# High products ahead of low ones, an earlier first weight, and a reordered start in a fused Macaron block

## The diff under test

1. Products are issued with all matmuls that use the high half of the stationary or moving x (or h, y) first, for all tiles of the contraction, then those with its low half. The wait for the low half stands between the two. This holds for gate and up, down, z, the channels and dt of the Mamba input, the projection of y, and the MLP's second product. The turn that stood after the first third of a gate-up product now stands after its high part. The first gate-up product also has the weights' low half in a group of its own, behind its wait.
2. y is turned into the bank `yx` rather than `tr`, and the next chunk's turn of xs into `tr` waits for `dtx`, not for y's low half.
3. The halo columns of the convolution are computed from the bank in one operation, with the bias added on GpSimd.
4. The first weight piece is loaded ahead of the first x, the first tiles' stages stand behind the first weight's magnitude, and the low halves of the first weight behind the magnitude of the third.
5. Idle turns ahead of the first x turn go from 12 to 18, ahead of the first gate-up from 6 to 14.

```diff
+        def high2(pe, out, w_hi, m_hi, m_lo, start, shared=False):
+            pe.matmul(out, w_hi, m_hi, start=start, stop=False, skip_group_check=shared)
+            return pe.matmul(out, w_hi, m_lo, start=False, stop=False, skip_group_check=shared)
+        def low1(pe, out, w_lo, m_hi, stop, shared=False):
+            return pe.matmul(out, w_lo, m_hi, start=False, stop=stop, skip_group_check=shared)
...
         def load_quantized(sp):
             for j, (src, part, at) in enumerate(jobs):
-                if j in (0, 3):
+                if j in (1, 3):
                     load_x(sp, j // 3)
...
-        def gate_up(pe, k, a, between=None):
+        def gate_up(pe, k, a, between=None, x_lows=0, w_lows=0):
             par, b = k % 2, min(a + BANK, 2 * F)
+            out = gu[par][:, a:b]
+            if w_lows:
+                for t in range(KD):
+                    pe.matmul(out, f_xT_hi[:, par, tile(t)], gu_hi[:, t, a:b], start=t == 0, stop=False)
+                pe.wait_ge(w_lo_ready, w_lows)
+                for t in range(KD):
+                    pe.matmul(out, f_xT_hi[:, par, tile(t)], gu_lo[:, t, a:b], start=False, stop=False)
+            else:
+                for t in range(KD):
+                    high2(pe, out, f_xT_hi[:, par, tile(t)], gu_hi[:, t, a:b], gu_lo[:, t, a:b], t == 0)
+            if between:
+                between()
+            if x_lows:
+                pe.wait_ge(xlo_ready, x_lows)
             for t in range(KD):
-                m = matmul3(...)
-                if t == 0 and between:
-                    between()
+                m = low1(pe, out, f_xT_lo[:, par, tile(t)], gu_hi[:, t, a:b], t == KD - 1)
...
-            keep_going(pe, hT_ps, 12)
+            keep_going(pe, hT_ps, 18)
             pe.wait_ge(xq_ready, 1)
...
-                keep_going(pe, gu[0], 6)
-                pe.wait_ge(xlo_ready, 1)
-                pe.wait_ge(w_lo_ready, 4)
+                keep_going(pe, gu[0], 14)
+                gate_up(pe, 0, 0, x_lows=1, w_lows=4)
...
-        def down_pe(pe, to, turned_h, first_t, end_t):
+        def down_pe(pe, to, turned_h, first_t, end_t, lows):
             hi, lo = turned_h
             for t in range(first_t, end_t):
-                m = matmul3(...)
+                high2(pe, to, hi[:, t, :], dn_hi[:, t, :], dn_lo[:, t, :], t == 0)
+            pe.wait_ge(hlo_ready, lows)
+            for t in range(first_t, end_t):
+                m = low1(pe, to, lo[:, t, :], dn_hi[:, t, :], t == KF - 1)
...
-                    dve.wait_ge(halo_chain, 4)
-                dve.tensor_tensor(xs_own[:, ct, 0:TAPS - 1], xs_own[:, ct, 0:TAPS - 1], halo_sum[:, ct, :], ALU.add)\
+                    dve.wait_ge(halo_chain, 5)
+                dve.scalar_tensor_tensor(xs_own[:, ct, 0:TAPS - 1], bank[:, 0:TAPS - 1], taps[:, ct, TAPS - 1:TAPS],
+                                         halo_sum[:, ct, :], ALU.mult, ALU.add).then_inc(halo_added, 1)
...
+            pool.tensor_tensor(halo_sum[:, :, :], halo_sum[:, :, :], spread(cbias[:, :], TAPS - 1), ALU.add).then_inc(halo_chain, 1)
...
-            pe.wait_ge(ylo_ready, ch)
+            pe.wait_ge(dtx_ready, ch)
             for ct in range(DT):
                 m = pe.transpose(tr[:, tile(ct)], xs_own[:, ct, tile(ch)], ident[:, :])
...
             pe.wait_ge(yg_ready, ch + 1)
-            pe.wait_ge(dtx_ready, ch + 1)
+            pe.wait_ge(yx_used, ch + 1)
             for k in range(DT):
-                m = pe.transpose(tr[:, tile(k)], yg[:, tile(k)], ident[:, :])
+                m = pe.transpose(yx[:, tile(k)], yg[:, tile(k)], ident[:, :])
...
+            pe.wait_ge(yhi_ready, ch + 1)
+            for k in range(DT):
+                high2(pe, yi[:, 0:D], yT_hi[:, k, :], out_hi[:, k, :], out_lo[:, k, :], k == 0)
             pe.wait_ge(ylo_ready, ch + 1)
             for k in range(DT):
-                m = matmul3(...)
+                m = low1(pe, yi[:, 0:D], yT_lo[:, k, :], out_hi[:, k, :], k == DT - 1)
...
-        PLAN = [("first_ffn", -4), ("amax", 0), ("inverse", 0), ("normal", 0), ("magnitude", 0), ("amax", 1), ("inverse", 1),
-                ("first_ffn", -3), ("codes", 0), ("normal", 1), ("magnitude", 1), ("amax", 2), ("inverse", 2),
-                ("turn_weights", 0), ("codes", 1), ("rest_weights", 0),
-                ("first_ffn", -2, {6: [("normal", 2)]}), ("magnitude", 2), ("turn_first_x",), ("turn_weights", 1), ("amax", 3),
+        PLAN = [("amax", 0), ("inverse", 0), ("normal", 0), ("magnitude", 0), ("first_ffn", -4), ("first_ffn", -3),
+                ("amax", 1), ("inverse", 1), ("codes", 0), ("normal", 1), ("magnitude", 1), ("amax", 2), ("inverse", 2),
+                ("turn_weights", 0), ("codes", 1),
+                ("first_ffn", -2, {6: [("normal", 2)]}), ("magnitude", 2), ("rest_weights", 0), ("turn_first_x",), ("turn_weights", 1), ("amax", 3),
```

More of the change, by code:

```diff
@@ L815, in ffn_act @@
             others(5)
-        def gate_up(pe, k, a, between=None):
+        def gate_up(pe, k, a, between=None, x_lows=0, w_lows=0):
             par, b = k % 2, min(a + BANK, 2 * F)
+            out = gu[par][:, a:b]
[12 more added lines that the diff above has]
+                pe.wait_ge(xlo_ready, x_lows)
             for t in range(KD):
-                m = matmul3(pe, gu[par][:, a:b], f_xT_hi[:, par, tile(t)], f_xT_lo[:, par, tile(t)],
-                            gu_hi[:, t, a:b], gu_lo[:, t, a:b], t == 0, t == KD - 1)
-                if t == 0 and between:
-                    between()
+                m = low1(pe, out, f_xT_lo[:, par, tile(t)], gu_hi[:, t, a:b], t == KD - 1)
             return m
         def first_x_turn_pe(pe):
-            keep_going(pe, hT_ps, 12)
+            keep_going(pe, hT_ps, 18)
             pe.wait_ge(xq_ready, 1)
@@ L837, in first_gate_up_pe @@
             if a == 0:
-                keep_going(pe, gu[0], 6)
-                pe.wait_ge(xlo_ready, 1)
-                pe.wait_ge(w_lo_ready, 4)
+                keep_going(pe, gu[0], 14)
+                gate_up(pe, 0, 0, x_lows=1, w_lows=4)
             else:
                 pe.wait_ge(w_lo_ready, 6)
-            gate_up(pe, 0, a, None if a == 0 else lambda: rest_weights_pe(pe, 3))
+                gate_up(pe, 0, a, lambda: rest_weights_pe(pe, 3))
         def last_gate_up_pe(pe, a):
             if a == 0:
-                pe.wait_ge(xlo_ready, LAST + 1)
                 pe.wait_ge(gu_used, LAST - 1)
@@ L851, in last_gate_up_pe @@
                 pe.wait_ge(h_chain, 2 * (LAST - 2) + 1)
-            m = gate_up(pe, LAST, a)
+            m = gate_up(pe, LAST, a, x_lows=LAST + 1 if a == 0 else 0)
             if a == 2 * BANK:
                 m.then_inc(gu_ready, 1)
-        def down_pe(pe, to, turned_h, first_t, end_t):
+        def down_pe(pe, to, turned_h, first_t, end_t, lows):
             hi, lo = turned_h
             for t in range(first_t, end_t):
-                m = matmul3(pe, to, hi[:, t, :], lo[:, t, :], dn_hi[:, t, :], dn_lo[:, t, :], t == 0, t == KF - 1)
+                high2(pe, to, hi[:, t, :], dn_hi[:, t, :], dn_lo[:, t, :], t == 0)
+            pe.wait_ge(hlo_ready, lows)
+            for t in range(first_t, end_t):
+                m = low1(pe, to, lo[:, t, :], dn_hi[:, t, :], t == KF - 1)
             return m
@@ L904, in h_down_pe @@
             if part == 1:
-                pe.wait_ge(hlo_ready, 2 * i + 2)
-                down_pe(pe, down_banks[i % 2], h_turned[i % 2], HA, KF).then_inc(down_ready, 1)
+                down_pe(pe, down_banks[i % 2], h_turned[i % 2], HA, KF, 2 * i + 2).then_inc(down_ready, 1)
                 return
@@ L913, in h_down_pe @@
                 pe.wait_ge(gu_used, LAST + (i - TILES))
-            pe.wait_ge(hlo_ready, 2 * i + 1)
-            down_pe(pe, down_banks[i % 2], h_turned[i % 2], 0, HA)
+            down_pe(pe, down_banks[i % 2], h_turned[i % 2], 0, HA, 2 * i + 1)
         def residual_dve(dve, i, bank):
@@ L936, in down @@
             def down(first_t, end_t):
-                return down_pe(pe, down_ps, (hT_hi, hT_lo), first_t, end_t)
+                return down_pe(pe, down_ps, (hT_hi, hT_lo), first_t, end_t, 2 * i + (1 if end_t <= HA else 2))
             if is_k and k > 0:
-                pe.wait_ge(xlo_ready, k + 1)
                 if before(k - 2):
@@ L948, in ffn_pe @@
                     pe.wait_ge(w_codes_ready, J)
-                gate_up(pe, k, 0)
+                gate_up(pe, k, 0, x_lows=k + 1)
             others(1)
@@ L1180, in use_bank, with by_token, by_channel @@
             return used_bank(g, n)
-        def by_token(pe, g, bank, to, t, cols):
+        def by_token(pe, g, bank, to, t, cols, turned):
+            pe.wait_ge(m_xhi_ready, turned)
             for kt in range(KD):
-                m = matmul3(pe, bank[:, to], m_xT_hi[g][:, kt, tile(t)], m_xT_lo[g][:, kt, tile(t)], in_hi[:, kt, cols],
-                            in_lo[:, kt, cols], kt == 0, kt == KD - 1)
```

(50 more changed lines are left out.)

## The computation

```python
def fp4_linear(x, w):                      # both sides in blocks of 16, E2M1 grid
    return jnp.einsum('bsk,nk->bsn', fp4_quant_dequant(x), fp4_quant_dequant(w))

def ffn(x):                                # H, I = 256, 704
    h = jax.nn.silu(fp4_linear(x, w_gate)) * fp4_linear(x, w_up)
    return fp4_linear(h, w_down)

def mamba2(x):                             # D_INNER 512, D_STATE 64, 8 heads, 4 taps
    zxbcdt = jnp.einsum('bld,ed->ble', x, in_proj_w)
    ...
    xBC = sum((conv_w[:, k] * xp[:, k:k + L, :] for k in range(4))) + conv_b
    ...                                    # silu, scan over tokens, + D * xs
    y = y * _silu(z)
    y = y * lax.rsqrt(jnp.mean(y * y, -1, keepdims=True) + EPS) * norm_w
    return jnp.einsum('ble,de->bld', y, out_proj_w)

x = x + 0.5 * ffn(layernorm(x))
x1 = layernorm(x)
x1 = x1 + mamba2(layernorm1(x1))
x1 = x1 + mlp(layernorm2(x1))              # 256 -> 1024 -> 256, exact gelu
x = x + x1
x = x + 0.5 * ffn(layernorm(x))
```

## The kernel as it stood

| what | value |
|---|---|
| median of 3 runs | 248.51 us (247.23 to 249.38) |
| profiled execution | 247.56 us |
| its span, slowest core | 245.8 us (cores 243.5 to 245.8) |
| PE busy | 208.4 us, 85% |
| DVE busy | 186.3 us, 76% |
| ACT busy | 158.6 us, 64% |
| POOL busy | 143.1 us, 58% |
| chain that ended last | PE 56%, DVE 18%, ACT 12%, POOL 6%, issue 4%, DMA 2% |

### Profiler output for the unedited kernel

How to read it: one execution, slowest core, us unless ns; L and a number is a source line. 1 busy time by engine, 2 the same in 40 slices (tenths; PEclk the granted TensorE clock), 3 DMA queues, 4 the chain that set the end, 5 groups by cost and what they waited for, 6 DMA issues and landing times.

```text
span 245.8 us, 3787 instructions; the slowest of 8 cores (243.5 to 245.8 us)
## 1 busy us (share of the span) xinstructions
PE 208.4 (85%) x1239; PEld 167.5 (68%) x1239; DVE 186.3 (76%) x408; ACT 158.6 (64%) x344; POOL 143.1 (58%) x209
## 2 busy tenths in 40 slices
PE   0037699989999998999898899999998997899884
PEld 0025577778888887877575446756798996687874
DVE  1898977978988777676979886677857467899851
ACT  2348689757897778779768688473374557445651
POOL 3087867965976864694787566763615023527630
PEclk9999679999999999999999999999999999999999
DMA  6999400000000000000000000000000000000011
GB/s 142 285 327 315 101 0 3 3 0 0 3 0 0 4 0 0 3 1 0 0 3 0 21 0 1 3 1 0 4 0 0 3 0 0 0 4 0 0 44 44
DMA packets 8051, 8.08 MB, mean 33 GB/s; under 512 B 2592, under 2 KB 7200, under 8 KB 8032
## 3 DMA queue, kind: packets, MB, share of 16 engines
q1 hardware_dynamic: 8032, 7.84, 11.1%
HBM read 7.19 MB, written 0.52 MB: 31 GB/s over the span
## 4 chain that ended last, share of the span: by engine, by line
PE 56%; DVE 18%; ACT 12%; POOL 6%; issue 4%; DMA 2%; SPq 0%; DVEq 0%; POOLq 0%; ACTq 0%
PE gu L309 9%; PE gu L311 8%; PE gu L310 8%; PE hT_ps L316 4%; PE hT_ps L1559 3%; PE xd L309 3%; PE xd L311 2%; DMA w<-in_L_ffn_w_gate 2%; PE xd L310 2%; PE hT_ps L326 2%; DVE xs_own L1271 2%; PE gu L316 2%; PE gu L1549 2%; ACT h_room L703 1%; PE gu L326 1%
## 5 line engine op out<-in xcount | busy, mean ns | idle before, releaser
L309 PE MATMUL gu<-gu_hi,f_xT_hi 128*128 128x512 f32 (+1 forms) x72 | 29.1, 404 | 3.1 <-ACT f_xT_lo L711 2.1
L310 PE MATMUL gu<-gu_lo,f_xT_hi 128*128 128x512 f32 (+1 forms) x72 | 27.5, 382 | 0.0
L311 PE MATMUL gu<-gu_hi,f_xT_lo 128*128 128x512 f32 (+1 forms) x72 | 27.5, 382 | 0.0
L584 POOL TENSOR_TENSOR hq<-h_magic,h_room 128x704 f32<-128x704 bf16 (+1 forms) x12 | 18.0, 1501 | 13.9 <-DVE h_room L686 13.9
L570 POOL TENSOR_TENSOR xq<-x_magic,f_xn 128x256 f32<-128x256 bf16 x12 | 8.6, 720 | 20.3 <-DVE f_xn L676 20.2
L316 PE MATMUL gu<-ident,wq 128*128 128x128 f32 x24 | 5.1, 352 | 16.3 <-POOL wq L452 16.3
L309 PE MATMUL xd<-dn_hi,hT_hi 128*128 128x256 f32 x60 | 18.1, 302 | 0.7 <-ACT hT_lo L899 0.6
L309 PEld LDWEIGHTS gu<-gu_hi,f_xT_hi 128*128 128x128 f32 x72 | 13.8, 192 | 5.3 <-ACT f_xT_lo L711 2.4
L311 PE MATMUL xd<-dn_hi,hT_lo 128*128 128x256 f32 x60 | 16.9, 281 | 0.0
L310 PE MATMUL xd<-dn_lo,hT_hi 128*128 128x256 f32 x60 | 16.8, 280 | 0.0
L587 POOL TENSOR_TENSOR hq<-hq,scale 128x704 f32<-128x704 f32 (+1 forms) x12 | 16.1, 1346 | 0.9
(11 more groups left out here) (360 smaller groups left out, 773.6 us busy)
## 6 DMA issues: line engine op xcount, KB each, us to landing
in_raw<-in_L_attn_in_proj_w SPq DMA_DIRECT2D x1, 1160.0 KB, 10.0
X<-in_L_attn_x SPq DMA_DIRECT2D x4, 256.0 KB, 7.7
fc_raw<-in_L_attn_fc_w SPq DMA_DIRECT2D x1, 1024.0 KB, 13.9
pj_raw<-in_L_attn_proj_w SPq DMA_DIRECT2D x1, 1024.0 KB, 15.2
w<-in_L_ffn_w_down SPq DMA_DIRECT2D x2, 352.0 KB, 7.6
out_raw<-in_L_attn_out_proj_w SPq DMA_DIRECT2D x1, 512.0 KB, 11.7
out_x<-X SPq DMA_DIRECT2D x4, 128.0 KB, 1.7
w<-in_L_ffn_w_gate SPq DMA_DIRECT2D x1, 384.0 KB, 5.9
```

The lines of the kernel that those rows point to most:

```text
L309: pe.matmul(out, w_hi, m_hi, start=start, stop=False, skip_group_check=shared)
L310: pe.matmul(out, w_hi, m_lo, start=False, stop=False, skip_group_check=shared)
L311: return pe.matmul(out, w_lo, m_hi, start=False, stop=stop, skip_group_check=shared)
L584: pool.tensor_tensor(hq[:, odd, cols], h_magic[:, odd, cols], h[:, odd, cols], ALU.subtract)\
```

## Measured

Change in run time: -2.7%.

The changed kernel takes 242.25 us (241.05 to 242.63) against 248.65 us before on the same chip. The ratio is 0.9733, with a 95% interval of 0.9669 to 0.9797, so it is faster by about 6.4 us. The ratio leaves out the execution of 242.63 us, in which one die of the chip was slower, so it is not quite the quotient of the two medians. The profiled execution took 241.05 us, with a span of 239.3 us.

The account below looks back on a forecast made before the run. The prediction took a chain of waits through load, quantizer and TensorE as the limit up to 51 us, then mostly TensorE. Terms summed to minus 5.0 us, minus 3.7 after losses, giving 244.8 us, range 241.0 to 248.3.

Parts of the forecast that it names:

- The first weight ahead of x: Load at the start: gains at least 0.49 us of issue, at most 2.4 us of x's bytes; 1.2 us taken.
- The high part of the first gate product ahead of x's low half: First gate product: its high part can run before the low half that ended at 27.31 us; minus 1.2 us.
- A low half of 1.03 us ahead of z: Chain of waits at 116.89 us: the low half's 1.03 us is partly hidden, so 0.7 us is gained.
- The turns between chunks: Three turns: x turn skips the 0.70 us wait at 153.11, VectorE and projection still wait; 0.4 us each, 1.2 in all.
- The end, 0.61 us twice: End of the kernel: waits of 0.61 us for low halves, twice, partly hidden; 0.9 us gained.
- The halo columns in one operation: Halo of the convolution: keeps its length on VectorE, with one more GpSimd sum; plus 0.2 us.
- A quarter lost to other engines: Whole kernel: about a quarter of the summed minus 5.0 us is lost to engines ending next, leaving minus 3.7.
- The other side: a longer stretch at the low clock: TensorE's 28 to 37 us stretch at granted 0.69 lengthens by nine, adding about 3 us; second tile delayed: 250.5 us.

## Afterwards

### Why the prediction was right or wrong

I forecast 244.8 us, with a range of 241.0 to 248.3, and faster; 242.25 us lies inside, 2.5 us lower than the likeliest case. The main cause of the outcome is that TensorE no longer waits for low halves of its operands before products that need only high halves. With the product order alone the last start on the eight cores came 3.7 us sooner on average (242.05 to 238.37 us) of the 6.1 us of the whole change, and the kernel took 244.78 us against 247.46. The largest piece, 1.7 us, is at the end: with only the down products back in their old order the last part took 9.1 us again instead of 7.40, and the kernel 244.58 us. Of the rest, 1.8 us come from the start, through the first weight's earlier load and the new order of the first stages, and 1.1 us from the turns between the chunks, where y has a bank of its own.

- **The first weight ahead of x, put at 1.2 us.** The mechanism was right and the size a little low. With x alone loaded first again, the first turn of a weight came 1.28 us later in the mean and the first h tile's turn 1.56. The bounds were 0.49 us of issue and 2.4 us of bytes; the first use of the weight moved by 1.60 us against the kernel before (6.31 to 4.71), between the two, and then the second piece ended last.
- **The high part of the first gate product ahead of x's low half, put at 1.2 us.** This step was wrong. Counted from the first turn of a weight the product did start 1.5 us sooner, but TensorE then waited 2.04 us for ScalarE, and with the product order alone the first h turn moved by 0.27 us, less than the cores differ. I had followed one wait and not asked who ends next: the first silu came no sooner (22.8 to 22.9 us after a weight's first turn on cores at the full granted clock, before and with the product order alone), and from it to the h turn the quantizer on ScalarE, VectorE and GpSimd takes 11.06 us whatever TensorE does.
- **The order of the first stages, put at nothing.** It had no term. Where it is in, the first silu comes 22.1 to 22.4 us after a weight's first turn instead of 22.8 to 22.9, about 0.7 us less (on cores at the full granted clock; one core with the old number of idle turns took 22.86). That the start came out near its forecast, 2.4 us forecast and 1.84 measured, is luck: this gain stands in for most of what the product order did not bring there.
- **A low half of 1.03 us ahead of z, put at 0.7.** The stretch from the first h turn to z lost 1.15 us. Of that 0.57 us came from the down products, which I had not counted there; the other 0.6 is near the term: the first z product now starts 1.0 us after ScalarE begins x's high half instead of 1.6.
- **The turns between chunks, put at 0.4 each, 1.2 in all.** They gave 1.09. But y's own bank without the product order gave 0.73, and the product order alone nothing (28.11 us with it and before): to start the projection before y's low half is done, xs must be turned already, and the products must be in the new order. This is the only stretch where the whole change gained more than its parts alone.
- **The end, 0.61 us twice, put at 0.9.** The term was mis-sized: it measured 1.72. I took ScalarE's operation as the price and a part of it as hidden. Nothing was hidden, and the wait is longer than the operation: from the subtraction's start to the first product went from 0.94 to 0.15 us and from 1.19 to 0.43, and the first product behind the wait also took 0.20 us to the next (236.78 to 236.98) where it now takes 0.12 (231.19 to 231.31).
- **The halo columns in one operation, put at plus 0.2.** The size was right, the reason was not. The whole change takes 0.27 us longer in that stretch than the product order alone (28.89 against 28.62). The operation was to keep its length; it fell from 1.19 to 0.22 us. It was on the chain of waits before, and its removal still gave nothing: ScalarE's silus ended next, and GpSimd's operation on `mix`, for which TensorE waits, now overlaps a VectorE operation that is ahead of it and takes 1.30 us instead of 1.04. Those 0.26 us are about the whole cost; that the overlap is what lengthens it is read from the traces and not tested by itself.
- **A quarter lost to other engines.** This step failed. The terms summed to 5.0 us and I took 1.3 off; the stretches are apart in time, and each later stretch had the same length whatever the ones before it gained, so nothing was lost at their borders. The part that went missing, at the start, was inside one stretch. The total came above the terms, 6.1 us by the marks against 5.0, of which the end makes 0.8.
- **The other side: a longer stretch at the low clock.** It did not come. In the profiled executions five cores instead of two had a granted clock of 1.00 from 22 to 37 us, and the slowest core had 0.81 from 28 to 37 us where the slowest before had 0.69. How many cores have it differs from run to run (seven with the product order alone), so this is not shown to be the change's doing.

### What to carry to other kernels

When an operand is split into a high and a low half, issue everything that needs only the high half first, over all tiles of the contraction, and put the wait for the low half between; it adds no instruction, and pays where the low half is made just before its use and TensorE is what ends next. At the first gate product here it was not, and the early start bought nothing. Price such a wait by the distance between TensorE's instructions around it, not by the operation that ends it. Gains in separate stages add in full if each stage's length is unaffected by when it starts; a gain inside a stage counts only if the engine that ends next is also ready, so look for that engine first. An engine that is made faster also starts its next work sooner: look at what that then collides with, as VectorE's early `out_lo` did with GpSimd's `mix`.

### What was not expected of the hardware

- A three-column operation on VectorE took 1.19 us where the same one took 0.10 us a little later. In the kernel before, VectorE's began at 124.66 us, while GpSimd was running three operations of 1.25 us from 122.07 to 125.83, and ended at 125.85, with the third. With the product order alone it began at 123.08 us and took 1.03, to 124.11; GpSimd's second ended at 124.10. On all 24 cores of the three kernels with this operation it took 0.96 to 1.30 us and ended 0.01 to 0.02 us after a GpSimd one. Rewritten so that its first input is read from PSUM, it took 0.22 us beside the same GpSimd work. The Trainium skill, "SBUF — State Buffer", section "Who interferes with whom", says that a VectorE instruction with two SBUF inputs contends with a GpSimd instruction that reads SBUF, and calls the pair of ports that the two engines share an exclusive lock; the end times in these traces agree with it.
- Cores of one program on the same chip have different granted TensorE clocks in the first 37 us. In the changed kernel, five cores at 1.00 took 22.1 to 22.2 us from the first turn of a weight to the first silu, and three at 0.89 took 22.6 to 23.2. So a core's dip to the 1.2 GHz level costs 0.5 to 1.1 us here, and the slowest core, which sets the time, is mostly one that had it (core 7 at 0.89 in the profile after, and in all four executions of the changed kernel a core whose mean granted clock was 0.993 or less).
